# Global attention on eight cores: every odd key block's softmax denominator moves from TensorE to VectorE, with regrouped transfers, PSUM banks, FFN transposes and key units

### Which function is being tuned?

```python
xn = layernorm(x)
v   = xn @ w_v + b_v                       # 16 heads of 64
wq, wk = split(xn @ w_wqk + b_wqk)         # windows of 64 tokens
wout = softmax(wq wk^T / 8 + w_bias) v     # per window
q, k = split(xn @ w_qk + b_qk)
out  = softmax(q k^T + g_bias) v           # all 8192 keys, g_bias per key
x = x + (wout + out) @ w_out + b_out
xn = layernorm(x)                          # FFN
xr, xk = mu_r*xn + (1-mu_r)*prev(xn), mu_k*xn + (1-mu_k)*prev(xn)
x = x + sigmoid(xr @ W_r.T) * (relu(xk @ W_k.T)**2 @ W_v.T)
```

### What does the change do?

Six things change. (1) Loads of x are issued one group earlier and xT stores earlier in the order of the issuing queue; the staging buffer of the window's values is doubled. (2) In the windowed attention the scores use one pair of banks, and values and denominators get two pairs. (3) TensorE adds up the denominators of the even key blocks only, four matmuls at every second step; VectorE multiplies the exponentials of each odd block by the key's factor and adds them to an fp32 sum (`odd_block`), which is split into two bf16 parts and added over the partitions by further matmuls in `denominators`. (4) A ring slot of an odd block is free once VectorE has read it too, that of an even block once its denominators are done. (5) A key unit is spread over 8 steps of four matmuls instead of 4 steps of eight; the query unit of a group goes with its key unit; VectorE evicts both after steps 7, 15, 23 and 31, and divides (`attention_end`) after step 4, or step 25 in chunk 1. (6) In the FFN the transposes of the next group move into the middle of the gate and value matmuls, and the mixes of the next group into the last two of four blocks.

```diff
@@ -95,7 +95,8 @@
...
-        vwst = PT[:, 0:4096].rearrange("p (b m) -> p b m", b=4)
+        vwst = [PT[:, 0:4096].rearrange("p (b m) -> p b m", b=4),
+                AO[:, 9216:13312].rearrange("p (b m) -> p b m", b=4)]
@@ -204,27 +203,37 @@
...
-            for G in range(NG):
+            def load_x(G):
+                e.wait_ge(s_nrm, 4 * (G - 2) + 4)
+                e.dma_start(out=xs[G % 2], in_=g["x_all"][512 * G:512 * (G + 1), :].rearrange(
+                    "(b p) m -> p b m", p=128)).then_inc(s_x[G % 2], 16)
+
+            def store_xT(G):
                 e.wait_ge(s_xe, 4 * G + 4)
                 e.dma_start(out=xT_d[G].rearrange("p (c t) -> p c t", c=8), in_=xT[G % 2]
                             ).then_inc(s_xst[G % 2], 16)
-                if G + 2 < NG:
-                    e.wait_ge(s_nrm, 4 * G + 4)
-                    e.dma_start(out=xs[G % 2],
-                                in_=g["x_all"][512 * (G + 2):512 * (G + 3), :].rearrange(
-                                    "(b p) m -> p b m", p=128)).then_inc(s_x[G % 2], 16)
+
+            load_x(2)
+            store_xT(0)
+            for G in range(NG):
+                if G + 3 < NG:
+                    load_x(G + 3)
+                if G + 1 < NG:
+                    store_xT(G + 1)
                 e.wait_ge(s_ve, 4 * G + 4)
                 e.dma_start(
                     out=vP_d.rearrange("c p (b m) -> p c b m", m=128)[:, :, 4 * G:4 * G + 4, :],
                     in_=vst[G % 2]).then_inc(s_vst[G % 2], 16)
                 if G < 5:
-                    e.wait_ge(s_vwe, 4 * G + 4 if G < 4 else 17)
-                    e.dma_start(out=vw_d[G].rearrange("p (b m) -> p b m", b=4)[:, 0:(4 if G < 4 else 1), :],
-                                in_=vwst[:, 0:(4 if G < 4 else 1), :]).then_inc(s_vwst, 16)
+                    nb = 4 if G < 4 else 1
+                    e.wait_ge(s_vwe, 4 * G + nb)
+                    e.dma_start(out=vw_d[G].rearrange("p (b m) -> p b m", b=4)[:, 0:nb, :],
+                                in_=vwst[G % 2][:, 0:nb, :]).then_inc(s_vwst[G % 2], 16)
 
             e.wait_ge(s_xst[0], 16 * 8)
             e.wait_ge(s_xst[1], 16 * 8)
-            e.wait_ge(s_vwst, 16 * 5)
+            e.wait_ge(s_vwst[0], 16 * 3)
+            e.wait_ge(s_vwst[1], 16 * 2)
             e.wait_ge(s_vm, 64)
@@ -420,12 +430,13 @@
...
                     e.wait_ge(s_wno, u)
                 cols = 512 if u < 32 else 16
-                e.reciprocal(out=recw[:, 0:cols], in_=bank(7)[:, 0:cols]).then_inc(s_wrc, 1)
+                e.reciprocal(out=recw[:, 0:cols], in_=bank(5 + 2 * (u % 2))[:, 0:cols]).then_inc(s_wrc, 1)
                 e.wait_ge(s_wrc, u + 1)
                 if u < 32:
                     b, s = u // 2, u % 2
@@ -456,12 +469,35 @@
...
+                e.wait_ge(s_ds, 32 * (it + 1))
+                e.tensor_copy(out=dhi, in_=dsum[it % 2]).then_inc(s_dh, 1)
+                e.wait_ge(s_dh, it + 1)
+                e.tensor_tensor(out=dlo, in0=dsum[it % 2], in1=dhi, op=AL.subtract
+                                ).then_inc(s_dl, 1)
+
+            def odd_block(it, t):
+
+                n = 64 * it + 2 * t + 1
+                e.wait_ge(s_ex, n + 1)
+                pp = PT[:, 2 * CW * (n % 8):2 * CW * (n % 8 + 1)]
+                f = eg[:, 2 * t + 1:2 * t + 2]
+                if t == 0:
+                    if it >= 2:
+                        e.wait_ge(s_dl, it - 1)
+                    i = e.tensor_scalar(out=dsum[it % 2], in0=pp, scalar1=f, scalar2=None,
+                                        op0=AL.mult)
+                else:
+                    e.wait_ge(s_ds, 32 * it + t)
+                    i = e.scalar_tensor_tensor(out=dsum[it % 2], in0=pp, scalar=f,
+                                               in1=dsum[it % 2], op0=AL.mult, op1=AL.add)
+                i.then_inc(s_ds, 1)
+
             def attention_end(it):
                 p, c = it // NC, it % NC
                 e.wait_ge(s_bc, it + 1)
                 if it > 0:
                     e.wait_ge(s_mul, it)
-                e.reciprocal(out=rec, in_=bank(6)[:, 0:CW]).then_inc(s_rec, 1)
+                e.reciprocal(out=rec, in_=bank(7)[:, 0:CW]).then_inc(s_rec, 1)
                 e.wait_ge(s_rec, it + 1)
                 if it > 0:
@@ -487,11 +523,20 @@
...
-                for k in range(8):
-                    unit_out(it // NC, 8 * (it % NC) + k)
-                    if k == 0 and it > 0:
+                p, c = it // NC, it % NC
+                if it > 0:
+
+                    sums_out(it - 1)
+                    unit_out((it - 1) // NC, 4 * ((it - 1) % NC) + 3)
+                    split_sums(it - 1)
+                for t in range(32):
+                    odd_block(it, t)
+                    if it > 0 and t == (25 if c == 1 else 4):
                         attention_end(it - 1)
-                sums_out(it)
+                    if t in (7, 15, 23):
+                        unit_out(p, 4 * c + t // 8)
+            sums_out(NP * NC - 1)
+            split_sums(NP * NC - 1)
             attention_end(NP * NC - 1)
 
 
@@ -663,9 +709,9 @@
...
-                if u >= 2:
-                    e.wait_ge(s_wex, u - 1)
-                if u < 2:
+                if u > 0:
+                    e.wait_ge(s_wex, u)
@@ -688,8 +734,8 @@
...
-                if u > 0:
-                    e.wait_ge(s_wno, u)
+                if u > 1:
+                    e.wait_ge(s_wno, u - 1)
@@ -748,69 +794,74 @@
...
-                        e.matmul(bank(4)[32 * q:32 * q + 32, 0:CW], VP[:, v0:v0 + 32],
-                                 PT[:, p0:p0 + CW], start=(j == 0), stop=(j == NJ - 1),
-                                 tile_position=(0, 32 * q), skip_group_check=True)
-                if t == 0 and it > 0:
+                        i = e.matmul(bank(4)[32 * q:32 * q + 32, 0:CW], VP[:, v0:v0 + 32],
+                                     PT[:, p0:p0 + CW], start=(j == 0), stop=(j == NJ - 1),
+                                     tile_position=(0, 32 * q), skip_group_check=True)
+                if t == 1 and it > 0:
                     e.wait_ge(s_cd, it)
-                for q in range(4):
-                    j, h = 2 * t + q // 2, q % 2
+
+                for q in range(4) if t % 2 else ():
+                    j, h = 2 * t - 2 + 2 * (q // 2), q % 2
                     slot = (64 * it + j) % 8
                     p0 = 2 * CW * slot + CW * h
                     i = e.matmul(bank(5)[32 * q:32 * q + 1, 0:CW], eg16[:, j:j + 1],
-                                 PT[:, p0:p0 + CW], start=(t == 0), stop=(t == 31),
+                                 PT[:, p0:p0 + CW], start=(t == 1), stop=(t == 31),
                                  tile_position=(0, 32 * q), skip_group_check=True)
                 i.then_inc(s_pv, 1)
 
...
...
+                p, k, c = it // NC, 4 * (it % NC) + t // 8, t % 8
+                G = unit_group(p, k)
+                if G is None:
+                    return
+                f = 16 * p + G
+                if c == 0:
+                    e.wait_ge(s_ux[f % 2], 16 * (f // 2 + 1))
+                    if f == 0:
+                        e.wait_ge(s_wk2, 128)
+                    else:
+                        e.wait_ge(s_uke, f)
+                for q in range(4):
+                    m = 128 * (p + 1) + 32 * q
+                    i = e.matmul(bank(6)[32 * q:32 * q + 32, :], w_k[:, c, m:m + 32],
+                                 xT[f % 2][:, c, :], start=(c == 0), stop=(c == 7),
+                                 tile_position=(0, 32 * q), skip_group_check=True)
+                if c == 7:
+                    i.then_inc(s_uk, 1)
...
@@ -823,10 +874,11 @@
...
-                if st % 32 == 5 and st >= 32:
-                    it = st // 32
-                    denominators(it - 1, keys_before(it // NC, 8 * (it % NC) + 1))
-            denominators(NP * NC - 1, 112)
+                it, c = st // 32, st // 32 % NC
+                if it > 0 and st % 32 == (25 if c == 1 else 4):
+
+                    denominators(it - 1, 5 * min(it // NC + (1 if c > 0 else 0), NP - 1))
+            denominators(NP * NC - 1, 35)
@@ -885,10 +937,13 @@
...
-                e.wait_ge(s_x1, min(4 * G + 9, 17))
                 e.wait_ge(s_ka, 8 * G + 8)
                 for b in range(4):
                     k = 4 * G + b
+                    if b < 2:
+                        e.wait_ge(s_x1, min(4 * G + 8 + b, 17))
+                    if b == 2 and G < 3:
+                        flip(G + 1)
                     if b >= 2:
                         e.wait_ge(s_sg, k - 1)
                     for h in range(2):
@@ -956,12 +1010,12 @@
...
-                    if G > 0:
-                        e.wait_ge(s_vwst, 16 * G)
+                    if G > 1:
+                        e.wait_ge(s_vwst[G % 2], 16 * (G // 2))
                     for b in range(4 if G < 4 else 1):
                         n = 4 * G + b
                         e.wait_ge(s_ve, n + 1)
```

(85 more changed lines are left out.)

### What did one profiled run look like?

One profiled execution on the slowest core, in us unless ns is written; L12 is line 12 of the kernel. 1 busy time (PEld: TensorE's weight loads), 2 busy tenths in 40 slices (PEclk: granted clock), 3 DMA queues, 4 the chain that ended last, 5 costly groups with the idle time before them and its releaser, 6 DMA issues.

```text
span 3248.1 us, 75959 instructions; the slowest of 8 cores (3223.6 to 3248.1 us)
## 1 busy us (share of the span) xinstructions
PE 2625.3 (81%) x29547; PEld 1044.7 (32%) x29620; DVE 888.3 (27%) x1172; ACT 2299.2 (71%) x2970; POOL 89.4 (3%) x111
## 2 busy tenths in 40 slices
PE   4667778768888888888888898888888887876888
PEld 2323333333332332333333233333333322222333
DVE  4344552671111111111121111111212110106654
ACT  2211112447999899899989989989998999992332
POOL 2000000000000000000000000000000030001110
PEclk9888889979999999999999999999999999998899
DMA  8645455105221222122122112112212231003111
GB/s 177 170 124 156 156 149 150 53 10 126 93 77 43 80 80 79 52 81 79 46 87 79 53 68 78 66 67 79 79 53 80 80 87 33 2 2 52 52 52 52
DMA packets 66362, 258.44 MB, mean 80 GB/s; under 512 B 8674, under 2 KB 25186, under 8 KB 47076
## 3 DMA queue, kind: packets, MB, share of 16 engines
q1 hardware_dynamic: 53060, 232.02, 21.1%
q0 software_dynamic: 12960, 21.57, 4.3%
HBM read 228.73 MB, written 46.40 MB: 85 GB/s over the span
## 4 chain that ended last, share of the span: by engine, by line
ACT 35%; PE 31%; issue 15%; DMA 8%; DVE 8%; ACTq 1%; SPq 1%; DVEq 0%
ACT PT L1021 34%; DMA XS<-x_all 7%; PE PS L733 7%; PE PS L751 5%; PE PS L783 3%; DVE MI L428 3%; PE PS L760 2%; PE PS L879 2%; DVE bst L319 2%; PE PS L846 2%; PE PS L615 2%; PE PS L896 2%; PE PS L659 2%; PE PS L904 2%; DVE ST L401 1%
## 5 line engine op out<-in xcount | busy, mean ns | idle before, releaser
L1021 ACT ACTIVATE PT<-PS 128x820 bf16<-128x820 f32 x2560 | 2009.1, 851 | 183.4 <-PE PS L733 145.5
L733 PE MATMUL PS<-QT,KT 64*128 64x410 bf16 x5120 | 868.6, 340 | 306.2 <-ACT PT L1021 298.0
L751 PE MATMUL PS<-PT,VP 128*32 128x410 bf16 x10240 | 681.1, 343 | 7.3 <-DVE MI L448 5.2
L733 PEld LDWEIGHTS PS<-QT,KT 64*128 64x128 bf16 x5120 | 282.7, 93 | 1051.4 <-issue 1043.8
L760 PE MATMUL PS<-PT,eg 128*1 128x410 bf16 x5120 | 442.3, 335 | 0.0
L478 DVE TENSOR_SCALAR KT<-PS,bias_s 128x512 bf16<-128x512 f32 x112 | 84.1, 751 | 957.0 <-PE PS L783 957.0
L615 PE MATMUL PS<-VP,XT 128*128 128x512 bf16 x1008 | 255.8, 415 | 99.3 <-DVE ST L401 60.0
L783 PE MATMUL PS<-XT,XS 128*32 128x512 bf16 x3584 | 271.1, 378 | 0.0
L751 PEld LDWEIGHTS PS<-PT,VP 128*32 128x32 bf16 x10240 | 155.3, 94 | 249.4 <-issue 249.4
L615 PEld LDWEIGHTS PS<-VP,XT 128*128 128x128 bf16 x1024 | 106.3, 105 | 246.5 <-issue 147.0
L448 DVE COPY MI<-PS 128x410 f32<-128x410 f32 x40 | 23.3, 583 | 521.7 <-PE PS L760 521.7
(11 more groups left out here) (103 smaller groups left out, 1430.3 us busy)
## 6 DMA issues: line engine op xcount, KB each, us to landing
XT<-xT_d SPq DMA_DIRECT2D x116, 1024.0 KB, 4.8
XS<-x_all SPq DMA_DIRECT2D x16, 2048.0 KB, 15.1
xT_d<-XT SPq DMA_DIRECT2D x16, 1024.0 KB, 10.1
vP_d<-ST SPq DMA_DIRECT2D x16, 1024.0 KB, 7.0
VP<-vP_d SPq DMA_DIRECT2D x8, 2048.0 KB, 7.8
XS<-x_all SPq DMA_DIRECT2D x16, 512.0 KB, 3.9
y<-XS SPq DMA_DIRECT2D x16, 512.0 KB, 2.6
vw_d<-PT SPq DMA_DIRECT2D x4, 1024.0 KB, 11.2
```

Source lines behind the costliest of these rows:

```text
L733: i = e.matmul(bank(2 * (n % 2) + h)[:, 0:CW], KT[r:r + 64, k0:k0 + 128], QT[r:r + 64, q0:q0 + CW], start=True, stop=True, tile_position=( ...
L751: e.matmul(bank(4)[32 * q:32 * q + 32, 0:CW], VP[:, v0:v0 + 32], PT[:, p0:p0 + CW], start=(j == 0), stop=(j == NJ - 1), tile_position=(0, ...
L1021: e.activation(out=PT[:, 2 * CW * slot:2 * CW * (slot + 1)].rearrange("p (h t) -> p h t", h=2), in_=bank(2 * (n % 2), 2).rearrange("p (h t ...
```

### How long did it take before?

| | us |
|---|---|
| time, median of 3 (lowest, highest) | 3246.31 (3239.26, 3257.77) |
| profiled execution, its own time | 3249.71 |
| span of its slowest core | 3248.1 |

### What did the forecast say?

The prediction took ScalarE's exponentials to bound the global attention, and waits to hold TensorE in the token stage. Gains of 85 + 30 + 15 + 10 = 140 us gave about 3106 us, 8 in 10 between 3030 and 3225.

### Faster or slower?

The kernel now needs 0.54% less time.

The median went from 3247.5 us to 3230.55 us, 11 executions each: ratio 0.9946, 95% interval 0.9929 to 0.9964. The kernel is 17 us faster, where 3106 us was forecast.

The account below looks back on a forecast made before the run.

Parts of the forecast that it names:

- the gains outside the attention: Token stage, windowed stage and FFN: fewer TensorE waits give back about 85, 30 and 15 us.
- the 110 us credited to TensorE's shorter path: Global attention: half the denominator matmuls and thinner key units cut ScalarE's waits for scores, credited 110 us.
- what VectorE's order costs: Global attention: VectorE falls behind after each reciprocal, holding TensorE and ScalarE about 2.5 us in 40 iterations, 100 us back.
- VectorE being nearly full: Global attention: 32 passes of 1.05 us, issue and about 11 us of copies fill 48 of 51 us per iteration.
- The odd ring slots: Global attention: with the units' evictions, odd slots hold TensorE and ScalarE behind VectorE; both within the 100 us.
- The strongest case for slower: Global attention: 1.4 us passes make VectorE the bound, costing 250 us more, ending near 3370 us; slower had chance 0.12.

### Why the forecast of 3106 us was wrong

**Main cause.** The change does two things that nearly cancel. New transfer order, second staging buffer, double banks and moved FFN transposes and mixes gained 118 us: with them alone the kernel took 3129.18 us against 3247.5 us. Moving half of the denominators to VectorE lost nearly all of it: with the whole change the kernel took 3230.55 us, and without VectorE's passes, TensorE adding up all denominators, 3132.05 us. So the move costs 98 us net: TensorE's shorter path gives almost nothing back, and the key evictions come late behind VectorE's new work. With only the division put behind the eviction, 41.5 us came back.

**Right: the gains outside the attention.** The forecast gave 85 us to the token stage, 30 us to the windowed stage and 15 us to the FFN, 130 us in all, against the 118 us measured. In the traces the first exponential starts 102.6 us earlier (637.6 against 740.2 us) where 115 was forecast, and the part behind the last start is 12.6 us shorter. The waits that were to go did go: the value matmuls waited 60.0 us for VectorE and 38.4 us for ScalarE before and 0.5 us for ScalarE after, the windowed values 12.2 us instead of 37.1. In the FFN the wait for the normalized tokens went from 24.1 to 5.1 us, while that for the mixes rose from 26.2 to 31.1 us, as forecast: they come later.

**Wrong: the 110 us credited to TensorE's shorter path.** This is the step that failed. The forecast read ScalarE's 145.5 us of idle time behind the scores as time that fewer and thinner matmuls would give back. The runs give almost none: eight-step key units instead of four-step ones moved the time from 3129.18 to 3132.05 us, and half of the denominator matmuls left out, with no pass on VectorE in their place (the odd blocks' share was missing from the sums), moved it to 3126.1 us, 6 us. Two steps with a key unit take 3.38 us with all of the matmuls and with half of them: four exponentials run in 3.10 us, then ScalarE waits 0.28 us for scores that stand behind the denominators of one of the two steps. After that wait TensorE issues two pairs of scores at once, and so the next step doesn't wait. The denominators that were taken away belonged to the step that doesn't wait; those that remained belong to the one that does. With the thinner units it is the same sum: by the exponentials' starts, eight steps took 13.52 us with four thick unit steps and four free ones, and four times 3.38, again 13.52 us, with eight thin ones. Spreading or halving the work over the steps did not shorten the wait of the step that has one. So the attention, forecast 10 us shorter (110 less 100 us for VectorE's order), became 101 us longer: 3230.55 against 3129.18 us.

**Right in size, partly by luck: what VectorE's order costs.** The forecast put 100 us on VectorE being nearly full, 48 of 51 us in each iteration, and in order, about 2.5 us in each of 40 iterations. Measured against the kernel without passes and splits, in which the odd blocks' denominators are left out (3126.1 us), it is 104 us. The passes took 1084 ns, where 1.05 us was estimated. But VectorE wasn't nearly full: from the first exponential to the last it was busy for 1740 of 2274 us. Nor is the loss spread over all iterations: by the exponentials' starts, 90 of the 100 us that the attention takes longer than in that kernel lie in 21 of them, chunks 2 to 4 of seven head pairs, and 62 of these in their steps 9 and 10 (all counted from 0). There a division precedes a key eviction. VectorE is still behind from the copies at the start of the iteration, then runs 4.1 us of division and three passes that take 3.42 us together, and only then evicts the unit; TensorE waits 2.3 us each time. With the division five steps later, behind that eviction, the kernel took 3189.01 us, 41.5 us less. Two parts of the 104 us had no term in the forecast: TensorE's lower clock behind these waits, and 8 us in one stretch where GpSimd works at the same time (both below). The odd ring slots, named as a second place of loss, hardly mattered: ScalarE waited 7.6 us for VectorE's passes in the whole kernel, all of it in that stretch.

**The strongest case for slower didn't happen.** It was a pass of 1.4 us, by which VectorE would bound the iteration. With 1084 ns it sat idle 480.6 us before its passes, 438.3 of them waiting for exponentials.

**What stays open.** Of the 104 us the order of the division explains 41.5. The rest is seen in places only, and none of them was changed by itself: a gap of about 1 us behind the matmuls that sum an iteration's denominators over the partitions (eight with VectorE's sums, four without), waits for later evictions, the first four steps of the 21 iterations (about 14 us in all by the exponentials' starts), and the 8 us beside GpSimd. No kernel was run with the division placed differently in chunk 1, with fewer columns per pass, or with the denominators taken from the steps that do wait.

### What carries over to other kernels?

Idle time of the bounding engine is worth what the step that waits gives back, so ask which of several steps in a row waits and whether the work taken away stands in that one; here half of the denominator matmuls were worth 6 us and thinner key units nothing, where 110 us were credited to both. Before work goes to an engine that seems free, look at what else stands in its program order: an eviction that used to run at once then waits behind the new work, and the engine that needs the bank waits with it, though the new work on average fits. If it must go there, put the long operations (here 4.1 us of division) behind the short ones that others wait for; here that was worth 41.5 us.

### What did the runs show of the hardware?

A wait of TensorE mostly cost more than its own length. After the 2.29 us stall before 1114.13 us (key matmuls waiting for their eviction) the granted clock fell to its lower level, 1.2 GHz, although TensorE was at work again. Stretches of the kernel after (busy us and instructions of PE, PEld, DVE, ACT, POOL, then granted clock, DMA share, GB/s):

```profile
1112.00:1114.00 2.00, 0.00 (x0) 0.00 (x0) 1.90 (x4) 0.60 (x1) 0.00 (x0) 1.00 0.86 340
1114.00:1116.00 2.00, 1.87 (x20) 0.68 (x24) 1.90 (x2) 1.01 (x2) 0.00 (x0) 0.66 0.38 160
1116.00:1118.00 2.00, 2.00 (x20) 0.46 (x16) 1.21 (x2) 1.23 (x2) 0.00 (x0) 0.50 0.00 0
1118.00:1120.00 2.00, 1.67 (x31) 0.54 (x20) 0.87 (x1) 2.00 (x4) 0.00 (x0) 0.98 0.00 0
```

At 0.50 the eight value matmuls took 0.87 us instead of 0.53, and ScalarE waited another 0.77 us. The clock fell during or behind 20 of the 21 stalls of 2.3 us. At one, before 1744.52 us, it stayed at 1.00; there the value matmuls took 0.53 us and ScalarE ran six exponentials without a second wait:

```profile
1745.30 0.53 PE L797 MATMUL PS<-PT,VP 128*32 128x410 bf16 x8
1745.36 4.82 ACT L1079 ACTIVATE PT<-PS 128x820 bf16<-128x820 f32 x6 [2.36 <-PE PS L779]
1746.00:1748.00 2.00, 1.48 (x22) 0.51 (x16) 1.40 (x2) 2.00 (x4) 0.00 (x0) 1.00 0.03 8
```

From 1110 to 2700 us the mean granted clock was 0.97 in the kernel after and 1.00 in the same stretch of the one without VectorE's passes. The Trainium skill, in "TensorE: Matmul & The Clock Gate", Part 1: The HAM clock gate, calls the halved clock the default state, which activity releases. The trace agrees in kind, with 0.50 behind the wait and 0.98 in the stretch from 1118 us.

On VectorE a pass with a per-partition factor and an fp32 running sum over 820 columns took 1084 ns on average, and the one that only multiplies, at the first step of an iteration, 641 ns.

```profile
L487 DVE TENSOR_SCALAR ST<-PT,eg 128x820 f32<-128x820 bf16 x40 | 25.7, 641 | 2.6 <-ACT PT L1079 2.6
```

VectorE's passes and GpSimd slowed each other. While GpSimd added a constant to rows of x, eight operations of 128x1024 in fp32, eight passes took 2547 to 2984 ns, where the median is 1072 ns and no other pass took over 1.1 us; GpSimd's eight took 24.2 us, and 18.5 us in the kernel with half of the denominators left out and no passes (third row). A step of two exponentials took 3.07 us in that stretch.

```profile
2620.17 24.21 POOL L308 TENSOR_TENSOR XS<-XS,cst_bc 128x1024 f32<-128x1024 f32 x8 [1986.38 <-DMA XS<-x_all]
2621.16 24.10 DVE L491 SCALAR_TENSOR_TENSOR ST<-PT,eg,ST 128x820 f32<-128x820 bf16 x8 [0.54 <-ACT PT L1079]
2538.03 18.52 POOL L307 TENSOR_TENSOR XS<-XS,cst_bc 128x1024 f32<-128x1024 f32 x8 [1903.83 <-DMA XS<-x_all]
```
